# Attention scores as products of 64 rows in two row groups, with block keys of two heads instead of four

## The chip, the cores and the metric

The kernel runs on one core of a Trainium2 chip. The metric is the device time of one execution in microseconds (us). A difference of under about 0.2% can't be told from none.

## The reference, cut to what matters

The network embeds 32 images of 36 patches and 32 text tokens each into 32 sequences of 68 tokens with 256 features. Then come a relative-position attention (8 heads of 32 features), a feed-forward block with quantised weights, a causal attention and a mixture of experts. The change lies in the first attention alone:

```python
q = xh @ Wq + bq
k = xh @ Wk + bk
v = xh @ Wv + bv
p = pe @ Wp
content = jnp.einsum('bqhd,bkhd->bhqk', q + u_bias, k)
pos_score = jnp.einsum('bqhd,khd->bhqk', q + v_bias, p)
pos_score = _rel_shift(pos_score)
score = (content + pos_score) / jnp.sqrt(jnp.float32(e))
attn = jax.nn.softmax(score, axis=-1)
ctx = jnp.einsum('bhqk,bkhd->bqhd', attn, v).reshape(b, s, e)
return ctx @ Wo + bo
```

All data of this part are float32.

## The kernel before, in words

Features lie on the 128 partitions in two halves (`c` = 0 and 1); a half holds four heads of 32 features. The 32 sequences, called batches below, are handled in eight groups of four (`GB`). Each engine has its own program, and semaphores tie them together.

The order of the attention is written out by `batches` (L382): it counts steps, and at step s each engine runs a list of parts, each for batch s minus a lag of its own. For PE (L1585) a step is: `content` (lag 4), `first`, `transpose_p` (lag 5), `values` (lag 5), `position` (lag 0), `transpose_ctx` (lag 6), `context` (lag 5), `second`. The parts `first` and `second` (L391, L402) make the products of a whole group, spread over its four steps: at the first step the keys of half 0 and of half 1, at the second the next group's queries of half 0 and an output product, at the third the other output product and the queries of half 1, at the fourth nothing. Keys, queries, output products and the transposed context all use PSUM bank 0 in turn; `turns` (L412) numbers these uses, PE tells with `at_turn` that the bank is full, and ACT or DVE with `at_free` that it has been emptied.

Scores are made for all heads of a half at once. For the content, DVE empties bank 0 into the block keys `kbd` (`evac_ko`, L1096): for each of the four heads h of a half one `tensor_scalar` adds the bias and multiplies by a mask `hmask[:, h]`, which is 1 on the 32 partitions of that head and 0 on the others. So `kbd` holds for each batch 4 x 68 columns, block-diagonal over the 128 partitions. `content` (L1522) multiplies the queries of a half (128 rows, 68 columns) with these 272 columns, once for each half, into banks 4 and 5. `position` (L1554) does the same with `pbd`, the projected position encoding, block-diagonal over four heads of 69 columns, into banks 2 and 3.

ACT copies the position scores to SBUF (L757), and SP sends them to DRAM and back (L454, L447) with another row length, which makes the relative shift; three buffers take turns. DVE adds them to the content scores (`add_scores`, L1075), takes the maximum of each row (L1080), POOL subtracts it (L568), ACT takes the exponential (L735). PE transposes the weights of each head (`transpose_p`, L1545), ACT copies them (L751), `context` (L1562) multiplies them with the values, DVE divides by the sum (L1066, L1068), PE transposes the result (L1538), and two output products for a group (L1573) end in DVE (L1091). DVE works on the ternary weights of the next stage in between (L957 to L971).

A float32 product shows as two records on PE and two weight loads on PEld in the profile, a transpose as one of each. Three other lines serve as yardsticks: L1459 (text embedding, products of 34 rows), L1722 and L1739 (second attention, products of 16 rows; L1700 there has 128 rows), and the window of 462 to 476 us around the latter.

Of the kernel before, what the change touches and what calls it, by code (L numbers as in the profile page):

```python
# [31 lines left out]
ALU = mybir.AluOpType  # L32
# [6 lines left out]
S = S_IMG + S_TXT  # L39
NTOK = B * S  # L40
D = 256
C = D // P
# [10 lines left out]
TAB = S_TXT + 2  # L53
H, DH = 8, 32
HC = H // C
DEEP = 4
SCORE_LAG = 4
LAG = 6
SHIFTS = 3
SP1 = S + 1  # L60
FF = 1024
FJ = FF // P
GB = 4
GN = GB * S
# [33 lines left out]
def program(nc, a, out):  # L98

    ctx = ExitStack()  # L100
    with ctx:
# [48 lines left out]
        bk0 = sb("bk0", [P, 1])  # L150
        bv0 = sb("bv0", [P, 1])
        bo0 = sb("bo0", [P, C])
        hmask = sb("hmask", [P, HC])
# [14 lines left out]
        r = last_experts()  # L168
        patches = r.take([EG, KP, EGN])
        r = Region(tm_t, 0, TILES * D)  # L170
# [5 lines left out]
        r = Region(yT_t, 0, C * NTOK)  # L176
# [4 lines left out]
        r = Region(moe_w, RAW_SLOT * WE, (RAW_SLOT + 1) * WE)  # L181
# [20 lines left out]


        r = Region(tm_t, 0, TILES * D)
        kbd = [r.take([C, GB, HC * S]) for _ in range(2)]
        r = Region(moe_w, HEAD_SLOT * WE, (HEAD_SLOT + 1) * WE)
        qu = [r.take([C, GN]) for _ in range(3)]
        qv = [r.take([C, GN]) for _ in range(2)]
        ctxT = [r.take([C, GN]) for _ in range(2)]
        r = last_experts()  # L210
# [3 lines left out]
        pbd = r.take([C, HC * SP1])  # L214
# [4 lines left out]
        prT = r.take([H, S], parts=S)  # L219
        vaug = [r.take([H, DH + 1], parts=S) for _ in range(2)]  # L220
        rz = r.take([H], parts=S)
        mx = [r.take([H], parts=S) for _ in range(2)]
        r = Region(moe_w, DIAG_SLOT * WE, (DIAG_SLOT + 1) * WE)
# [4 lines left out]
        r = last_experts()  # L228
# [12 lines left out]
        r = Region(tm_t, TILES * D - JP * 2 * GB * (S + 2), TILES * D)  # L241
        uu = [r.take([2, GB, S + 2]) for _ in range(JP)]
        r = Region(tm_t, 0, TILES * D // 2)
        av = [r.take([2, GN]) for _ in range(2)]

        r = Region(moe_w, DIAG_SLOT * WE, (DIAG_SLOT + 1) * WE)
# [15 lines left out]
        r = Region(tm_t, 0, TILES * D)  # L262
# [13 lines left out]
        r = Region(yT_t, 0, C * NTOK)  # L276
# [25 lines left out]
        r = Region(yT_t, 0, C * NTOK)  # L302
# [9 lines left out]
        ps = ctx.enter_context(nc.psum_tensor("ps", [P, 8, PSUM_W], F32))  # L312
# [588 lines left out]
        def _(dve):  # L901

            n = [0]
# [31 lines left out]
            for c in range(C):  # L935
                ins = dve.tensor_scalar(posb[:, c], posb[:, c], bproj[:, c:c + 1], None, ALU.add)
# [117 lines left out]
            dve.wait_ge(at_wvops, C + 1)  # L1054
            for c in range(C):
                dve.tensor_tensor(bo_v[:, c:c + 1], ps[:, 6, c:c + 1], bo0[:, c:c + 1], ALU.add)
            dve.tensor_scalar(bqv[:, :], bqv[:, :], wsum[:, 0:1], None, ALU.add).then_inc(at_bias, 1)
            dve.wait_ge(at_bias, 1)

# [22 lines left out]
            def evac_ko(uses):  # L1082

                for use in uses:
                    what, g, c = use
                    if what == "q":
                        continue
                    dve.wait_ge(at_turn, turns[use] + 1)
                    if what == "out":
                        dst = hT[:, c, g * GN:(g + 1) * GN]  # L1090
                        dve.scalar_tensor_tensor(dst, ps[:, 0, 0:GN], bo_v[:, c:c + 1], dst, ALU.add,  # L1091
                                                 ALU.add).then_inc(at_free, 1)
                    else:
                        wait(dve, at_cps, GB * (g - 1))
                        for h in range(HC):
                            ins = dve.tensor_scalar(  # L1096
                                kbd[g % 2][:, c].rearrange("p b (h n) -> p b h n", h=HC)[:, :, h],
                                ps[:, 0, 0:GN].rearrange("p (b n) -> p b n", b=GB), bk0[:, 0:1], hmask[:, h:h + 1],
                                ALU.add, ALU.mult)
                        ins.then_inc(at_free, 1)  # L1100

# [343 lines left out]
        def _(pe):  # L1445
            pe.wait_ge(ld_emb, 64)
            for g in range(EG):
                pe.wait_ge(ld_patch[g], 16)
                for c in range(C):
                    m = g * C + c  # L1450
                    wait(pe, emb_out, m - 3)
                    for k in range(KP):
                        ins = pe.matmul(ps[:, m % 4, 0:EGN], wproj[:, k, c * P:(c + 1) * P],  # L1453
                                        patches[:, g, k], start=(k == 0), stop=(k == KP - 1))
# [62 lines left out]
            def content(b):  # L1517
                g = b // GB
                wait(pe, at_free, turns["k", g, 1] + 1)
                wait(pe, at_s, b)  # L1520
                for c in range(C):
                    ins = pe.matmul(ps[0:S, 4 + c, 0:HC * S], qu[g % 3][:, c, b % GB * S:(b % GB + 1) * S],  # L1522
                                    kbd[g % 2][:, c, b % GB], start=True, stop=True)
                ins.then_inc(at_cps, 1)

            def values(b):
# [22 lines left out]
            def position(b):  # L1549
                g = b // GB  # L1550
                wait(pe, at_free, turns["q", g, 1] + 1)
                wait(pe, at_posp, b)
                for c in range(C):
                    ins = pe.matmul(ps[0:S, 2 + c, 0:HC * SP1], qv[g % 2][:, c, b % GB * S:(b % GB + 1) * S],  # L1554
                                    pbd[:, c], start=True, stop=True)
                ins.then_inc(at_posps, 1)

            def context(b):
                pe.wait_ge(at_pT, b + 1)
                pe.wait_ge(at_v, b + 1)  # L1560
                for h in range(H):
                    ins = pe.matmul(ps[0:S, 1, h * (DH + 1):(h + 1) * (DH + 1)], prT[:, h], vaug[b % 2][:, h],  # L1562
                                    start=True, stop=True)
                ins.then_inc(at_ctxps, 1)

# [406 lines left out]
```

## Time and profile before

| | |
|---|---|
| median of three runs | 788.4 us (787.51 to 788.71) |
| profiled execution | 792.1 us, its span 790.2 us |
| PE, busy share of the span | 80% (633.8 us) |
| DVE / ACT / POOL | 51% / 34% / 18% |
| mean granted clock of TensorE | 0.879 of 2.4 GHz |
| attention stage | 62.7 to 264.9 us, a quarter of the span |

How to read the rows: a row of a timeline gives start and length in us, engine, line and operation, output and inputs, partitions x elements, how many records it merges (x), and in brackets the idle time of the engine before it and what ended it. Records of PE overlap, so the time of a block is read from the start of its row to the start of the next. A row of windows gives the stretch, its length, then busy us and instructions of PE, PEld, DVE, ACT and POOL, the granted clock (1.00 is 2.4 GHz, 0.50 is 1.2 GHz), the share of DMA and its GB/s. A row of waits gives who waited for whom, the sum in us, how often, and the longest. The chain of waits is the work that ended last, followed back from the end.

### The profile page before, as it was taken

Reading aid. Unit: us, or ns where it says so; the run is one execution under the profiler, and the core shown is the slowest. Engines: PE = TensorE matmul, PEld = TensorE weight load, DVE = VectorE, ACT = ScalarE, POOL = GpSimd, SP = SyncE. Lnnn points to the kernel's source line nnn. Section 1 sums busy time; section 2 is a strip of 40 time slices with the busy share of each in tenths; the row PEclk is TensorE's granted clock in tenths of the full one; section 3 lists DMA queues with packets and bytes.
Section 4 is the critical chain, followed back from the end, with each engine's and each line's share of the span. In section 5 each row is a group of like instructions: output and inputs, shape, how many; then the busy total and the mean of one; then the engine's idle time right before and its main releaser. Section 6 shows DMA issues by size and latency. Waiting matters only on the chain.

```text
span 790.2 us, 11604 instructions
## 1 busy us (share of the span) xinstructions
PE 633.8 (80%) x3552; PEld 459.4 (58%) x3553; DVE 401.1 (51%) x913; ACT 268.8 (34%) x589; POOL 146.2 (18%) x178
## 2 busy tenths in 40 slices
PE   4975788989897638899895499968049999999994
PEld 3752466666666326677674356658026767676763
DVE  5375566555564696988877722272202232323233
ACT  0054354554544227545442231133002222222220
POOL 1020231211224531111111500020620000000065
PEclk9986799999999659999998577765559999999998
DMA  9810333222232700000000670000210010101034
GB/s 344 288 71 8 56 60 60 57 56 56 55 58 60 300 0 1 1 0 1 1 2 0 264 322 0 0 0 1 73 60 27 28 40 27 40 27 40 27 114 160
DMA packets 51865, 54.99 MB, mean 70 GB/s; under 512 B 39516, under 2 KB 47358, under 8 KB 49632
## 3 DMA queue, kind: packets, MB, share of 16 engines
q1 hardware_dynamic: 49544, 48.44, 19.7%
q0 software_dynamic: 1920, 5.51, 2.2%
q10 hardware_dynamic: 360, 0.52, 0.2%
q8 instruction: 23, 0.38, 0.2%
q14 instruction: 18, 0.15, 0.1%
HBM read 35.76 MB, written 18.70 MB: 69 GB/s over the span
## 4 chain that ended last, share of the span: by engine, by line
PE 63%; DVE 17%; issue 9%; ACT 4%; POOL 3%; DMA 3%; DVEq 1%; SPq 0%; ACTq 0%; POOLq 0%
PE ps L1825 11%; PE ps L1846 11%; PE ps L1562 4%; DVE tm L1096 3%; PE ps L1453 3%; PE ps L1616 3%; PE ps L1554 3%; PE ps L1836 3%; PE ps L1573 2%; PE ps L1522 2%; POOL sorted_rows L644 2%; PE ps L1577 2%; PE ps L1700 2%; PE ps L1782 2%; PE ps L1545 2%
## 5 line engine op out<-in xcount | busy, mean ns | idle before, releaser
L1825 PE MATMUL ps<-moe_w,yT 128*128 x192 | 89.0, 607 | 0.6 <-ACT yT L869 0.6
L1846 PE MATMUL ps<-moe_w,yT 128*128 x384 | 86.9, 379 | 1.4 <-ACT yT L880 1.4
L1846 PEld LDWEIGHTS ps<-moe_w,yT 128*128 128x128 f32 x384 | 72.9, 190 | 21.3 <-issue 12.6
L1616 PE MATMUL ps<-tm,moe_w 128*128 128x272 f32 x288 | 71.2, 392 | 0.5 <-DVE tm L1155 0.5
L568 POOL TENSOR_TENSOR moe_w<-moe_w 68x544 f32<-68x544 f32 x32 | 38.6, 1207 | 136.3 <-DVE moe_w L1080 136.3
L1616 PEld LDWEIGHTS ps<-tm,moe_w 128*128 128x128 f32 x288 | 53.1, 189 | 11.1 <-DVE tm L1155 0.7
L1390 DVE COPY yT<-ps 128x512 f32<-128x512 f32 x24 | 16.6, 691 | 80.9 <-PE ps L1825 80.9
L1825 PEld LDWEIGHTS ps<-moe_w,yT 128*128 128x128 f32 x192 | 35.5, 195 | 37.0 <-issue 36.9
L657 POOL DMA_INDIRECT hT<-sorted_out,posu x17 | 16.2, 951 | 179.9 <-DMA sorted_out<-yT 175.0
L1404 DVE TENSOR_TENSOR yT<-ps,wi 128x256 f32<-128x256 f32 x24 | 10.2, 424 | 71.9 <-PE ps L1846 71.9
L869 ACT ACTIVATE yT<-ps 128x256 f32<-128x256 f32 x24 | 9.2, 385 | 102.8 <-PE ps L1814 102.8
L1562 PE MATMUL ps<-moe_w 68*68 68x33 f32 x512 | 37.8, 230 | 3.7 <-ACT moe_w L740 3.4
L1554 PE MATMUL ps<-moe_w 128*68 128x276 f32 x128 | 39.7, 437 | 0.8 <-ACT moe_w L757 0.8
L1096 DVE TENSOR_SCALAR tm<-ps,bk,hmask 128x272 f32<-128x272 f32 x64 | 31.4, 551 | 15.1 <-PE ps L1577 15.1
L1562 PEld LDWEIGHTS ps<-moe_w 68*68 68x68 f32 x512 | 35.9, 147 | 5.3 <-ACT moe_w L751 4.0
L792 ACT ACTIVATE moe_w<-ps,convb 128x272 f32<-128x272 f32 x48 | 23.4, 487 | 39.5 <-PE ps L1616 39.4
L1522 PE MATMUL ps<-tm,moe_w 128*68 128x272 f32 x128 | 35.9, 404 | 0.0
L751 ACT ACTIVATE moe_w<-ps 68x544 f32<-68x544 f32 x32 | 19.8, 620 | 44.3 <-PE ps L1545 44.3
L1453 PE MATMUL ps<-moe_w,tm 128*128 128x288 f32 x96 | 25.4, 430 | 11.5 <-DMA bproj<-in_b_proj 11.5
L874 ACT ACTIVATE yT<-ps 128x512 f32<-128x512 f32 x24 | 14.3, 597 | 59.1 <-PE ps L1825 59.1
L1396 DVE TENSOR_SCALAR yT<-ps,yT 128x128 f32<-128x128 f32 x96 | 27.0, 344 | 12.1 <-PE ps L1836 12.1
L880 ACT ACTIVATE yT<-ps,yT 128x128 f32<-128x128 f32 x96 | 27.4, 368 | 15.6 <-PE ps L1836 15.6
(222 smaller groups left out, 1214.6 us busy)
## 6 DMA issues: line engine op xcount, KB each, us to landing
moe_w<-in_moe_w SPq DMA_DIRECT2D x8, 2048.0 KB, 14.7
shift<-moe_w SPq DMA_DIRECT2D x32, 146.6 KB
moe_w<-shift SPq DMA_DIRECT2D x32, 144.5 KB
moe_w<-in_patches SPq DMA_DIRECT2D x4, 864.0 KB, 12.0
sorted_rows<-moe_w SPq DMA_DIRECT2D x3, 1024.0 KB, 9.9
sorted_out<-moe_w SPq DMA_DIRECT2D x3, 1024.0 KB, 11.4
yT<-sorted_rows SPq DMA_DIRECT2D x24, 128.0 KB, 2.1
sorted_out<-yT SPq DMA_DIRECT2D x24, 128.0 KB, 1.7
```

Source lines behind the costliest of these rows:

```text
L568: gp.tensor_tensor(sx[b % 2], sx[b % 2], mx[b % 2].unsqueeze(2).to_broadcast([S, H, S]), ALU.subtract).then_inc(at_sub, 1)
L880: ins = act.activation(hTm[:, j], ps[:, 2, j * P:(j + 1) * P], ACT.Relu, bias=b1s[par][:, j:j + 1])
L1096: ins = dve.tensor_scalar(kbd[g % 2][:, c].rearrange("p b (h n) -> p b h n", h=HC)[:, :, h], ps[:, 0, 0:GN].rearrange("p (b n) -> p b n", ...
L1396: ins = dve.tensor_scalar(hTm[:, j], ps[:, 3, (j - FJ // 2) * P:(j - FJ // 2 + 1) * P], b1s[par][:, j:j + 1], 0.0, ALU.add, ALU.max)
L1453: ins = pe.matmul(ps[:, m % 4, 0:EGN], wproj[:, k, c * P:(c + 1) * P], patches[:, g, k], start=(k == 0), stop=(k == KP - 1))
L1522: ins = pe.matmul(ps[0:S, 4 + c, 0:HC * S], qu[g % 3][:, c, b % GB * S:(b % GB + 1) * S], kbd[g % 2][:, c, b % GB], start=True, stop=True)
L1554: ins = pe.matmul(ps[0:S, 2 + c, 0:HC * SP1], qv[g % 2][:, c, b % GB * S:(b % GB + 1) * S], pbd[:, c], start=True, stop=True)
L1562: ins = pe.matmul(ps[0:S, 1, h * (DH + 1):(h + 1) * (DH + 1)], prT[:, h], vaug[b % 2][:, h], start=True, stop=True)
L1616: ins = pe.matmul(ps[:, CONV_BANKS[n % 2], 0:GN], diag[:, PE_CHUNKS.index(j), k], uu[j // 2][:, j % 2, :, k:k + S], start=(k == 0), stop=( ...
L1825: ins = pe.matmul(ps[:, half, :], xT[par][:, c * P:(c + 1) * P], moe_w[:, bass.ds(e * WE + c * FF + half * PSUM_W, PSUM_W)], start=(c == 0 ...
L1836: ins = pe.transpose(ps[:, 2 + j // 4, j % 4 * P:(j % 4 + 1) * P], h1[:, j * P:(j + 1) * P], ident[:, :])
L1846: ins = pe.matmul(ps[:, 4 + par, 0:D], hTm[:, j], moe_w[:, bass.ds(e * WE + C * FF + j * D, D)], start=(j == 0), stop=(j == FJ - 1))
```

## The change

Block keys hold two heads instead of four. A new mask `hmask2` is 1 on the heads 0 and 2 of a half in its first column and on the heads 1 and 3 in its second, so that the upper 64 partitions hold a block-diagonal pair of heads and the lower 64 another pair, side by side in the same 2 x 68 columns. `content` and `position` then make four products where there were two: for each half c the upper 64 rows (r = 0) and the lower 64 rows (r = 1), 136 and 138 columns each. Products of r = 0 write one bank and those of r = 1 the other, the two halves c beside each other. The heads therefore lie in the order (r, c, head of the pair) in all score tiles, and `context` picks the values' head by that index. DVE builds `hmask2` once, before the attention.

```diff
--- before.py
+++ after.py
@@ -53,6 +53,7 @@
 TAB = S_TXT + 2
 H, DH = 8, 32
 HC = H // C
+HR = HC // 2
 DEEP = 4
 SCORE_LAG = 4
 LAG = 6
@@ -202,7 +203,8 @@
 
 
         r = Region(tm_t, 0, TILES * D)
-        kbd = [r.take([C, GB, HC * S]) for _ in range(2)]
+        kbd = [r.take([C, GB, HR * S]) for _ in range(2)]
+        hmask2 = r.take([HR])
         r = Region(moe_w, HEAD_SLOT * WE, (HEAD_SLOT + 1) * WE)
         qu = [r.take([C, GN]) for _ in range(3)]
         qv = [r.take([C, GN]) for _ in range(2)]
@@ -1054,6 +1056,8 @@
             dve.wait_ge(at_wvops, C + 1)
             for c in range(C):
                 dve.tensor_tensor(bo_v[:, c:c + 1], ps[:, 6, c:c + 1], bo0[:, c:c + 1], ALU.add)
+            dve.wait_ge(consts, 10)
+            dve.tensor_tensor(hmask2, hmask[:, 0:HR], hmask[:, HR:HC], ALU.add)
             dve.tensor_scalar(bqv[:, :], bqv[:, :], wsum[:, 0:1], None, ALU.add).then_inc(at_bias, 1)
             dve.wait_ge(at_bias, 1)
 
@@ -1092,10 +1096,10 @@
                                                  ALU.add).then_inc(at_free, 1)
                     else:
                         wait(dve, at_cps, GB * (g - 1))
-                        for h in range(HC):
+                        for h in range(HR):
                             ins = dve.tensor_scalar(
-                                kbd[g % 2][:, c].rearrange("p b (h n) -> p b h n", h=HC)[:, :, h],
-                                ps[:, 0, 0:GN].rearrange("p (b n) -> p b n", b=GB), bk0[:, 0:1], hmask[:, h:h + 1],
+                                kbd[g % 2][:, c].rearrange("p b (h n) -> p b h n", h=HR)[:, :, h],
+                                ps[:, 0, 0:GN].rearrange("p (b n) -> p b n", b=GB), bk0[:, 0:1], hmask2[:, h:h + 1],
                                 ALU.add, ALU.mult)
                         ins.then_inc(at_free, 1)
 
@@ -1519,8 +1523,11 @@
                 wait(pe, at_free, turns["k", g, 1] + 1)
                 wait(pe, at_s, b)
                 for c in range(C):
-                    ins = pe.matmul(ps[0:S, 4 + c, 0:HC * S], qu[g % 3][:, c, b % GB * S:(b % GB + 1) * S],
-                                    kbd[g % 2][:, c, b % GB], start=True, stop=True)
+                    for r in range(2):
+                        half = slice(r * HR * DH, (r + 1) * HR * DH)
+                        ins = pe.matmul(ps[0:S, 4 + r, c * HR * S:(c + 1) * HR * S],
+                                        qu[g % 3][half, c, b % GB * S:(b % GB + 1) * S],
+                                        kbd[g % 2][half, c, b % GB], start=True, stop=True)
                 ins.then_inc(at_cps, 1)
 
             def values(b):
@@ -1551,15 +1558,19 @@
                 wait(pe, at_free, turns["q", g, 1] + 1)
                 wait(pe, at_posp, b)
                 for c in range(C):
-                    ins = pe.matmul(ps[0:S, 2 + c, 0:HC * SP1], qv[g % 2][:, c, b % GB * S:(b % GB + 1) * S],
-                                    pbd[:, c], start=True, stop=True)
+                    for r in range(2):
+                        half = slice(r * HR * DH, (r + 1) * HR * DH)
+                        ins = pe.matmul(ps[0:S, 2 + r, c * HR * SP1:(c + 1) * HR * SP1],
+                                        qv[g % 2][half, c, b % GB * S:(b % GB + 1) * S],
+                                        pbd[half, c, r * HR * SP1:(r + 1) * HR * SP1], start=True, stop=True)
                 ins.then_inc(at_posps, 1)
 
             def context(b):
                 pe.wait_ge(at_pT, b + 1)
                 pe.wait_ge(at_v, b + 1)
-                for h in range(H):
-                    ins = pe.matmul(ps[0:S, 1, h * (DH + 1):(h + 1) * (DH + 1)], prT[:, h], vaug[b % 2][:, h],
+                for n in range(H):
+                    h = n // HR % C * HC + n // HC * HR + n % HR
+                    ins = pe.matmul(ps[0:S, 1, h * (DH + 1):(h + 1) * (DH + 1)], prT[:, n], vaug[b % 2][:, h],
                                     start=True, stop=True)
                 ins.then_inc(at_ctxps, 1)
```

## Rows read from the trace of the kernel before

**Rows 1.** Windows over the attention stage.

```profile
66.60:83.60 17.00, 12.12 (x25) 5.77 (x25) 11.04 (x14) 4.48 (x9) 0.79 (x2) 0.50 0.10 20
...
83.60:93.90 10.30, 5.68 (x31) 3.54 (x30) 7.64 (x14) 2.54 (x5) 2.00 (x1) 1.00 0.34 61
93.90:100.70 6.80, 6.80 (x36) 4.97 (x35) 2.99 (x5) 2.62 (x6) 2.01 (x1) 0.50 0.32 62
100.70:118.80 18.10, 15.61 (x138) 11.54 (x137) 12.17 (x23) 10.23 (x24) 6.20 (x4) 1.00 0.34 60
118.80:228.10 109.30, 96.85 (x806) 72.84 (x806) 62.70 (x130) 53.65 (x119) 21.87 (x20) 1.00 0.30 57
```

**Rows 2.** Windows of five groups of four batches, 106.58 to 215.43 us: sum and mean.

```profile
sum 108.85, PE 96.42 PEld 72.24 DVE 62.98 ACT 54.05 POOL 22.77; mean PE 19.28 PEld 14.45 DVE 12.60 ACT 10.81 POOL 4.55
```

**Rows 3.** Timeline of PE in one group of four batches.

```profile
154.97 0.32 PE L1538 MATMUL ps<-ident,moe_w 68*128 68x68 f32 x2 [0.69 <-DVE tm L1096]
...
158.84 0.72 PE L1577 MATMUL ps<-yT,wq_bd 128*128 128x272 f32 x2 [1.14 <-DVE tm L1096]
...
163.37 1.08 PE L1522 MATMUL ps<-tm,moe_w 128*68 128x272 f32 x4
164.28 1.08 PE L1573 MATMUL ps<-moe_w 128*128 128x272 f32 x4
165.20 0.64 PE L1545 MATMUL ps<-ident,moe_w 68*68 68x68 f32 x8
165.68 0.38 PE L1530 MATMUL ps<-ident,yT 128*68 128x128 f32 x2
...
170.11 0.67 PE L1545 MATMUL ps<-ident,moe_w 68*68 68x68 f32 x8 [0.58 <-ACT moe_w L735]
```

**Rows 4.** Waits of PE in the same five groups.

```profile
PE ps L1577 <- DVE tm L1096: 5.7, 5, 1.1
PE ps L1538 <- DVE tm L1096: 3.5, 5, 0.7
```

**Rows 5.** Timeline of DVE and ACT in the group of rows 3.

```profile
152.87 1.96 DVE L1096 TENSOR_SCALAR tm<-ps,bk,hmask 128x272 f32<-128x272 f32 x4
...
168.65 0.49 ACT L766 ACTIVATE moe_w<-ps,bqv 128x272 f32<-128x272 f32 x1 [0.82 <-PE ps L1577]
...
169.41 0.65 ACT L735 ACTIVATE moe_w<-moe_w 68x544 f32<-68x544 f32 x1
```

**Rows 6.** Chain of waits at the start of the stage: start, us, what.

```profile
69.15 1.96 DVE tm L1096 x4
...
79.36 6.78 DMA moe_w<-shift
...
90.58 0.91 DVE tm L1096 x2
...
92.51 0.73 PE ps L1577 x2
```

**Rows 7.** Products of line L1459: duration min/median/max, first and last start.

```profile
L1459 PE MATMUL ps<-tm x8: 589/589/693, 36.9 to 40.0; 34*128 34x512 f32 x8
```

**Rows 8.** Timeline of PE around products of 16 rows.

```profile
467.69 1.18 PE L1739 MATMUL ps<-tm,pj 16*128 16x272 f32 x4
468.71 0.65 PE L1722 MATMUL ps<-tm 16*68 16x68 f32 x8
469.29 1.98 PE L1700 MATMUL ps<-tm,wqkv 128*16 128x272 f32 x4
```

**Rows 9.** Windows around the same products.

```profile
462.50:469.30 6.80, 6.80 (x70) 5.13 (x69) 1.62 (x5) 1.82 (x4) 0.00 (x0) 1.00 0.97 412
469.30:472.80 3.50, 3.50 (x15) 1.76 (x15) 0.86 (x3) 0.87 (x2) 0.00 (x0) 0.51 0.06 23
```

**Rows 10.** Timeline of PE at the lower clock.

```profile
97.27 2.06 PE L1522 MATMUL ps<-tm,moe_w 128*68 128x272 f32 x4
99.12 1.11 PE L1545 MATMUL ps<-ident,moe_w 68*68 68x68 f32 x8
```

## The prediction

> **What bounds the kernel now.** I read the windows over the attention stage first [rows 1], because the change lies in it alone. From 100.7 us on PE is busy for 86 to 89% of the time and its clock is granted in full (2.4 GHz). Before that the stage starts in jerks: PE is nearly half idle from 83.6 to 93.9 us, and the clock is at its lower level (1.2 GHz) from 66.6 to 83.6 and from 93.9 to 100.7 us. Five groups of four batches in the middle take the same time, 108.85 us together: 21.77 us each, 19.28 of them PE, against 12.60 of DVE and 10.81 of ACT [rows 2]. So a steady group has 2.5 us without PE, and a microsecond that PE saves is worth up to one.
>
> The timeline of PE in one group [rows 3] says where the 2.5 us lie: 0.69 us ahead of the context transposes (L1538) and 1.14 ahead of the next query product (L1577), both until the block keys (L1096) are done, and 0.58 ahead of the weights' transposes (L1545) until the exponential. The waits of five groups [rows 4] repeat the first two: 3.5 and 5.7 us, in five places each. DVE's timeline shows why [rows 5]: four L1096 instructions of 0.49 us fill 1.96 us, and PSUM bank 0, which keys, queries, transposes and output share, stays taken until the last. The chain of waits [rows 6] has the same instructions in the jerky start, four blocks from 69.15 to 90.58 us: two ahead of the first score transfer, which lands at 86.14, and two between it and the query product at 92.51.
>
> **Keys for two heads.** L1096 issues two instructions instead of four per half group, 32 less in all. A block lasts 0.98 us instead of 1.96. The first block of a group then ends at 152.87 + 0.98 = 153.85, and PE is ready for L1538 at 154.97 - 0.69 = 154.28: the 0.69 us go. The second frees bank 0 0.98 us earlier, and of the 1.14 us 0.16 are left, or more if the content products ahead of that wait get shorter. That is 1.67 us for each of the six groups of keys from 108 us on: 10.0 us. In the start four blocks lie on the chain: 4 x 0.98 = 3.9 us. Together **13.9 us saved**. The ends: all 32 instructions on the path, 32 x 0.49 = 15.7; and, if the start waits for its transfer anyway and ACT or POOL take over a little in each group, 8. The new mask is one tiny addition, under the 0.49 us of a 272-column instruction on the same engine, issued with the output bias, some 10 us before the first query product; its wait for the constants is one that PE has passed before its first token transposes. It costs nothing, or those 0.49 us if that cover is gone. Scores keep their banks and widths (272 and 276 columns in two banks), so evacuations, subtractions and all DMAs stay as they are; only the order of the heads in them differs, and the context product picks it up by its index.
>
> **Products of 64 rows.** A content block (L1522) is four records of 272 columns now and takes 0.91 us to the next product [rows 3]: 0.229 us a record. A position block is the same with 276. After the change a block is eight records of 136 or 138 columns, 0.115 us each. Ends: one after another, 8 x 0.115 = 0.92, no gain; both row groups side by side all the time, 0.46. Nothing in the trace runs two row groups together. The order of issue is two records of the upper rows, two of the lower, two of the upper, two of the lower; the two records of one product share their rows, so if order is kept, only the second record of a product can lie beside the first of the next. That is five lengths, 0.57 us, nearer to the lower end; I take it because rows and PSUM banks of the two groups are disjoint and nothing in the code orders them. The Trainium skill ("TensorEngine Tiling (Array Packing)", Key Properties) has different tiles load and multiply in parallel; no run here shows it.
>
> Loads: eight records of 34 rows x 512 columns start between 36.9 and 40.0 us [rows 7], 0.44 us apart, and 512 columns at the price above are 0.43; so a load hides behind the record before it, in the same rows. Eight loads of 68 columns are at most 0.06 us each (L1545's eight records take 0.48 us [rows 3]), 0.48 in all, and fit under 0.57. The Trainium skill ("TensorE: Matmul & The Clock Gate", Part 3) says that a load overlaps running products only where the row group differs. By that rule four loads of a block would lie bare, 0.24 us, the 0.15 us saved below would be 0.09 lost in each of 36 blocks, and the sum would give about 788; the trace disagrees, at L1459.
>
> Going from full depth to fewer rows and back costs something: the four 16-row records of L1739 take 1.02 us to the next line instead of 0.91, and the eight of L1722 behind them 0.58 instead of the 0.48 of L1545 [rows 3, 8]. So 0.10 us each way. A block comes to 0.57 + 0.20 = 0.77: 0.15 us saved. Of the eight blocks of a group two gain nothing: content ahead of L1577 (which waits for the keys) and content ahead of L1545 (which waits for the exponential; ACT comes to it only behind two query evacuations [rows 5], which nothing shortens). 6 blocks x 0.15 x 6 groups = **5.4 us saved**. Ends: all eight lengths in a row, 0.20 us lost in 56 blocks (eight vanish in the exponential's wait), 11.2 lost; full overlap, 0.26 saved in 48 blocks, 12.5.
>
> **The clock.** This part speaks against the change. From 462.5 us on PE has no idle time, and still the granted clock falls to its lower level at 469.3, right behind the 16-row products L1739 and L1722 [rows 8, 9]. In the attention stage the clock rose at 83.6 us [rows 1] behind query and position products of 128 rows, and at 100.7 behind position, context and content products. Position and content become half as deep. At the lower level four records of L1522 take 1.85 us instead of 0.91 [rows 10]. From the query product at 92.5 to 118.8 us, where the first output product comes, are 26.3 us, 6.8 of them at the lower level; their work at the full clock, without the waits of 2.4 us and with 0.15 saved in nine blocks, is 26.3 - 3.4 - 2.4 - 1.4 = 19.1 us. All of it at the lower level is 38.2, 11.9 more than now; all at the full level saves the 3.4 that it costs today. I take 6 lost, near the middle, since no row decides it. Later the output products (L1573) stay 128 deep, and I expect the clock to hold with them. The end of the stage, where no position products are left, gets one step at the lower level: a step's 4.82 us of PE twice, less 0.6 of waits that this fills, 4.2. **10 us lost** in all; ends: 3.4 saved, and with four steps more at the lower level 29 lost.
>
> **Sum.** -13.9 - 5.4 + 10 = -9.3 us. The profiled execution took 792.1 us (span 790.2 and 1.9 around it), 3.7 over the median 788.4; it would go to 782.8, the median to **779**.
>
> **Rivals.**
> 1. Full overlap, clock as now: -13.9 - 12.5 = -26.4, 762 us. For it: disjoint rows and banks. Against it: pairs of records with shared rows. The Trainium skill's page "TensorEngine Tiling (Array Packing)" (Theoretical Speedup) has up to twice the speed for 64 rows, which is this case. Chance 0.13.
> 2. Overlap as forecast, but the clock is lost in steady groups too, at the step with the exponential's wait, where PE idles and neither queries nor output products come: 11.9 in the start and four steps of 4.2 make 28.7, less 19.3 saved: +9.4, 798 us, slower. It decides from two such steps on. For it: rows 8 and 9. Against it: the clock of 1.00 through all of 118.8 to 228.1 us, with waits of 0.6 to 1.1 us in every group. Chance 0.20.
> 3. The two row groups run one after the other, clock as now: -13.9 + 11.2 = -2.7, 786 us. Chance 0.09.
> 4. One after the other, and half-deep products lose the clock: the 112.5 us of PE from 100.7 to 228.1 once more, less 14.9 of idle time, are up to 97 us; half of that gives 835 us. Chance 0.20.
>
> **Chances and range.** The forecast, 770 to 787 us, gets 0.38. Faster or slower counts from 0.2% on, 1.6 us, which is about what runs of this kernel can tell from no change. Faster: nearly all of the forecast, rival 1, half of rival 3: 0.54. Same: 0.09. Slower: rivals 2 and 4, little else: 0.37. The range of 760 to 812 holds the forecast, rivals 1 to 3 and the nearest part of rival 4; rival 4's rest lies beyond it. Since cases of both signs hold much, the forecast's own 770 to 787 stands beside it.
>
> **What would show it.** Right: L1096 x32 and no wait of L1538 for it; lower-row records of L1522 and L1554 that start before the upper-row record ahead of them has streamed, a block of 0.7 to 0.8 us; a clock of 1.00 through the steady groups, each about 21.77 - 1.67 - 0.9 = 19.2 us long. Wrong: eight records evenly 0.115 us apart (rivals 3, 4); a granted clock well under 1.00 between 118.8 us and the stage's end (rivals 2, 4); a wait of L1545 of no more than 0.58 us, for then content didn't get shorter.

## The result and the profile after

The changed kernel takes 796.8 us (median of 20 runs, 789.37 to 811.19), the kernel before beside it 791.06 (20 runs, 787.51 to 801.68). The ratio is 1.0051, 95% interval 1.0028 to 1.0073: **slower by 0.5%, about 4 us** (5.7 us between the two medians), where 779 us, some 9 us faster, was forecast. A ratio here leaves out runs over 1.5% above the fastest of their kernel; where that cuts into a kernel's own spread, the median of all runs is given too. The profiled execution of the change took 806.2 us (span 804.1), one of its longer ones.

TensorE's granted clock has a mean of 0.828 in that execution, against 0.879 before. Every run lists its mean clock, and the time goes with it: of the 20 runs the fastest has 0.850 at 789.37 us, the slowest 0.825 at 811.19. The runs of the kernel before that stand beside the experiments have 0.863 to 0.887, so every run of the change has lost some clock; where it is lost is read from the one profiled execution, and a median run (0.840) loses less. The windows over the attention stage, cut where the clock changes (stretch, length, busy us and instructions of PE, PEld, DVE, ACT and POOL, granted clock, DMA share, GB/s), answer to [rows 1]:

```profile
80.48:83.88 3.40, 1.61 (x16) 0.81 (x12) 0.51 (x1) 0.95 (x2) 0.00 (x0) 1.00 0.34 71
83.88:121.60 37.72, 35.81 (x231) 26.72 (x231) 18.71 (x32) 14.35 (x31) 10.20 (x6) 0.50 0.30 54
121.60:124.84 3.24, 3.24 (x15) 1.96 (x14) 1.02 (x3) 0.00 (x0) 0.00 (x0) 0.50 0.28 52
124.84:172.63 47.79, 43.68 (x469) 32.95 (x468) 25.20 (x52) 25.92 (x60) 10.92 (x10) 1.00 0.32 58
172.63:193.11 20.48, 20.47 (x116) 14.88 (x116) 7.66 (x16) 5.71 (x13) 2.18 (x2) 0.50 0.28 51
193.11:220.41 27.30, 24.80 (x274) 18.74 (x273) 13.82 (x28) 15.53 (x36) 6.55 (x6) 1.00 0.29 53
220.41:237.48 17.07, 17.07 (x108) 12.59 (x106) 6.74 (x15) 4.78 (x11) 2.18 (x2) 0.50 0.27 52
```

Before, the clock was full from 100.7 us to 254.3, as [rows 1] show up to 228.1 and these windows behind it:

```profile
228.10:254.30 26.20, 22.73 (x224) 18.23 (x223) 14.45 (x30) 11.55 (x27) 8.07 (x7) 1.00 0.22 41
254.30:264.90 10.60, 7.19 (x31) 4.68 (x28) 2.12 (x6) 1.28 (x4) 10.60 (x19) 0.50 0.92 376
```

Now it is at its lower level for all of 83.9 to 124.8 us, and twice more in the steady groups. PE is 95% busy in the first of these stretches and wholly busy in the other two: once there, the lower level stays although PE hardly pauses.

Two groups between, at the full clock, show what the change does without the clock; they answer to [rows 2]:

```profile
128.50:148.21 19.71, 18.09 (x196) 13.61 (x194) 10.64 (x22) 10.53 (x24) 4.37 (x4) 1.00 0.32 58
148.21:167.91 19.70, 18.09 (x195) 13.59 (x194) 10.64 (x22) 10.53 (x24) 4.37 (x4) 1.00 0.34 61
```

A group takes 19.7 us instead of 21.77 (forecast: 19.2). PE's waits in these two groups (sum, how often, longest), against [rows 4]:

```profile
PE ps L1552 <- ACT moe_w L737: 1.8, 2, 0.9
PE ps L1588 <- DVE tm L1100: 1.0, 2, 0.5
PE ps L1573 <- ACT moe_w L742: 0.5, 2, 0.2
```

The context transposes (L1545 now) wait for no keys any more. The query product (L1588) still waits 0.5 us instead of 1.14, the weights' transposes (L1552) 0.9 instead of 0.58 for the exponential, and the context (L1573) has a small new wait for the copy of the values (L742). The timeline of PE, from the first of these groups and then from the second, against [rows 3]:

```profile
132.44 1.15 PE L1573 MATMUL ps<-moe_w 68*68 68x33 f32 x16
133.52 0.68 PE L1528 MATMUL ps<-tm,moe_w 64*68 64x136 f32 x8
134.13 0.73 PE L1588 MATMUL ps<-yT,wk_bd 128*128 128x272 f32 x2
134.69 0.64 PE L1552 MATMUL ps<-ident,moe_w 68*68 68x68 f32 x8
...
150.91 0.39 PE L1537 MATMUL ps<-ident,yT 128*68 128x128 f32 x2
151.22 0.69 PE L1563 MATMUL ps<-moe_w 64*68 64x138 f32 x8
151.84 0.34 PE L1545 MATMUL ps<-ident,moe_w 68*128 68x68 f32 x2
152.15 1.15 PE L1573 MATMUL ps<-moe_w 68*68 68x33 f32 x16
```

The content block (L1528) takes 0.61 us to the next product, where four records took 0.91 to 0.95. Between its neighbours it saves less, for the products on both sides of it take longer to follow. From the context (L1573) to the weights' transposes (L1552) are 2.25 us here (132.44 to 134.69), against 2.37 before:

```profile
128.34 1.12 PE L1562 MATMUL ps<-moe_w 68*68 68x33 f32 x16
129.30 1.11 PE L1522 MATMUL ps<-tm,moe_w 128*68 128x272 f32 x4
130.25 0.62 PE L1577 MATMUL ps<-yT,wk_bd 128*128 128x272 f32 x2
130.71 0.64 PE L1545 MATMUL ps<-ident,moe_w 68*68 68x68 f32 x8
```

That is 0.12 us for this content block. With an output product on each side it is 0.05 (142.74 to 145.52, against 162.37 to 165.20 before). The single records of a content block, PE only (start in us, duration in ns), run in four pairs:

```
129.139 331    129.146 331
129.310 275    129.317 275
129.425 277    129.432 277
129.541 277    129.549 276
```

The trace doesn't name the rows of a record; since the records of 128-row products start one by one (0.23 us apart before, 0.12 apart in e9 below), one of each pair is taken to belong to the upper rows and one to the lower. They start 7 ns apart, and the pairs follow each other at 0.115 us. So the two row groups run side by side all the time: four lengths and not the forecast's five. The rest of the 0.61 us lies at the ends: 0.17 us to the second pair, for the first loads, and 0.21 from the last pair to the next product (in the block at 133.52). That is what the Trainium skill says ("TensorEngine Tiling (Array Packing)", Key Properties: tiles load and multiply in parallel), and this trace agrees. The Trainium skill's rule that a load overlaps running products only in another row group ("TensorE: Matmul & The Clock Gate", Part 3) would leave the later loads bare too; the even 0.115 us speak against it here.

The first fall of the clock in the steady groups, on PE's timeline:

```profile
170.11 0.67 PE L1552 MATMUL ps<-ident,moe_w 68*68 68x68 f32 x8 [0.88 <-ACT moe_w L737]
170.61 0.38 PE L1537 MATMUL ps<-ident,yT 128*68 128x128 f32 x2
170.93 0.69 PE L1563 MATMUL ps<-moe_w 64*68 64x138 f32 x8
171.55 0.34 PE L1545 MATMUL ps<-ident,moe_w 68*128 68x68 f32 x2
171.85 1.34 PE L1573 MATMUL ps<-moe_w 68*68 68x33 f32 x16
173.12 1.18 PE L1528 MATMUL ps<-tm,moe_w 64*68 64x136 f32 x8
174.23 1.27 PE L1588 MATMUL ps<-yT,wk_bd 128*128 128x272 f32 x2
```

It comes 2.5 us behind the exponential's wait; the next fall, at 220.4 us, does too (its wait of 0.88 ends at 217.76). In e1, e8 and e10 below each fall in the five steady groups comes within 3 us behind this wait as well, in e4 two of three. The wait alone doesn't bring a fall: the same 0.88 us at 130.70, 150.41 and 198.05 pass without one. From 172.6 us on a content block takes 1.11 us and not 0.61.

### The profile page after: what moved, and what is told of

Its sections match the earlier page's. It is cut to its first block, busy times and chain, and to the rows that moved or that the text cites. A ratio compares the mean times of both kernels' runs of the same rounds, so it can differ in the third digit from the quotient of the medians.

```text
span 804.1 us, 12085 instructions
## 1 busy us (share of the span) xinstructions
PE 659.6 (82%) x3808; PEld 481.2 (60%) x3809; DVE 387.0 (48%) x882; ACT 266.9 (33%) x589; POOL 145.4 (18%) x178
## 3 DMA queue, kind: packets, MB, share of 16 engines
q1 hardware_dynamic: 49544, 48.44, 19.3%
## 4 chain that ended last, share of the span: by engine, by line
PE 66%; DVE 14%; issue 8%; ACT 4%; POOL 3%; DMA 2%; DVEq 1%; SPq 0%; ACTq 0%; POOLq 0%
PE ps L1836 11%; PE ps L1857 10%; PE ps L1573 5%; PE ps L1457 3%; PE ps L1627 3%; PE ps L1584 3%; PE ps L1588 3%; PE ps L1847 3%; PE ps L1563 3%; PE ps L1552 2%; PE ps L1528 2%; POOL sorted_rows L646 2%; PE ps L1793 2%; PE ps L1711 2%; DVE moe_w L1204 1%
## 5 line engine op out<-in xcount | busy, mean ns | idle before, releaser
L1573 PE MATMUL ps<-moe_w 68*68 68x33 f32 x512 | 46.5, 254 | 3.5 <-ACT moe_w L742 3.5
L1573 PEld LDWEIGHTS ps<-moe_w 68*68 68x68 f32 x512 | 44.1, 175 | 6.0 <-ACT moe_w L753 4.5
L1825 PE MATMUL ps<-ident,yT 128*128 128x128 f32 x48 | 9.4, 279 | 27.1 <-DMA yT<-sorted_rows 27.1
L1552 PE MATMUL ps<-ident,moe_w 68*68 68x68 f32 x256 | 25.9, 257 | 5.4 <-ACT moe_w L737 5.4
L1552 PEld LDWEIGHTS ps<-ident,moe_w 68*68 68x68 f32 x256 | 22.2, 135 | 13.4 <-ACT moe_w L737 8.0
```

Of the source, the lines that this page charges most:

```text
L1552: ins = pe.transpose(ps[0:S, 6 + h // HC, h % HC * S:(h % HC + 1) * S], pr[b % 2][:, h], ident[0:S, 0:S])
```

## The experiments

The theory throughout is that half-deep products cost the granted clock and so hide what the change saves; the text of each run says what it and its rivals expect. One table serves for nearly all. The three stretches are read from the timeline of each profiled execution: first query product to first output product (the start), to the first output product of the sixth group (five steady groups), to the start of the last record of the output products (the end). These are single executions: those of the change and of e11 took 9 and 5 us more than their kernel's median, those of e2 and e3 7 and 4 us less. What lies outside the three stretches takes 589 to 597 us in all of them, 591.3 before and 592.9 in the change, so the large differences arise within the attention. Ratios are to the kernel before beside it.

| kernel | start | five groups | end | stage, us | median of all runs / before | ratio (95%) |
|---|---|---|---|---|---|---|
| before | 54.5 | 108.2 | 36.2 | 198.9 | | |
| the change | 57.2 | 112.8 | 41.1 | 211.2 | 796.8 / 791.06 | 1.0051 (1.0028 to 1.0073) |
| e3, keys only | 47.5 | 100.1 | 41.9 | 189.5 | 785.36 / 790.06 | 0.9950 (0.9922 to 0.9978) |
| e1, content only | 47.5 | 101.4 | 40.7 | 189.6 | 784.93 / 790.06 | 0.9945 (0.9919 to 0.9972) |
| e2, position only | 51.5 | 109.9 | 35.7 | 197.1 | 795.84 / 790.32 | 1.0026 (0.9983 to 1.007) |
| e4, products only | 62.3 | 126.1 | 41.5 | 230.0 | 822.92 / 790.06 | 1.0428 (1.0384 to 1.0472) |
| e5, added products | 49.4 | 98.0 | 42.4 | 189.9 | 787.07 / 790.06 | 0.9972 (0.995 to 0.9994) |
| e8, other order | 57.7 | 116.5 | 39.7 | 213.9 | 805.66 / 790.32 | 1.0189 (1.014 to 1.0238) |
| e9, position full rows | 48.6 | 100.5 | 41.8 | 190.9 | 785.43 / 790.61 | 0.9934 (0.9907 to 0.996) |
| e10, full rows in the start | 48.7 | 105.7 | 39.7 | 194.0 | 788.11 / 790.61 | 0.9958 (0.9932 to 0.9984) |
| e11, full rows later | 57.6 | 100.6 | 40.7 | 198.9 | 792.97 / 790.61 | 1.0023 (0.9991 to 1.0054) |

**Keys alone (e3).** The kernel before, with two of its four key instructions; half of the heads' scores are therefore not the reference's.

```diff
-                        for h in range(HC):
+                        for h in range(HC // 2):
```

> The kernel before with two of the four key instructions in each half group; the other two heads' blocks keep what lay in memory, so the scores of half the heads are not the reference's. All products are as before. Theory A: the keys' term alone, 10 to 14 us faster (ratio 0.982 to 0.988), clock at 1.00 from 101 us to the end of the stage, groups of 20.1 us. Theory B: other waits take the place of the keys' one, under 5 us faster (ratio 0.994 to 1.000).

Five groups shrink by 8.1 us, 1.62 each (forecast 1.67), and the start by 7.0 (forecast 3.9). But the end gets 5.7 us longer, and the runs give only 0.5%, 4 us, which is in theory B's range. No other wait of PE takes the keys' place in the steady groups, though, as that theory had it; the windows show where the clock went:

```profile
93.37:226.49 133.12, 125.29 (x1070) 94.80 (x1069) 71.81 (x146) 69.92 (x156) 30.22 (x26) 1.00 0.34 60
226.49:236.73 10.24, 9.56 (x45) 6.79 (x44) 3.65 (x8) 2.37 (x5) 2.18 (x2) 0.50 0.32 61
236.73:246.97 10.24, 7.50 (x83) 6.16 (x81) 4.53 (x9) 4.49 (x11) 4.98 (x5) 1.00 0.04 15
246.97:260.62 13.65, 10.68 (x43) 7.42 (x42) 5.56 (x15) 2.30 (x5) 9.83 (x17) 0.50 1.01 415
```

From 226 us to its end at 254.3 the stage has 10.24 and 7.3 us at the lower level here; the kernel before had 8.9 (254.3 to 263.2). This kernel has no product of 64 rows. The fall at 226.49 us comes 0.9 us behind the first context block that waits 0.73 us for ACT's copy of the values (225.63), when the position products have run out. In e1, e5 and e9 the end's fall comes there too, within 0.5 us. The kernel before has the same wait at 238.85 and keeps its clock to 254.3, so why the clock falls earlier behind faster groups was not settled.

**Keys and content of 64 rows (e1).** The change with the position products of before; ACT's copy puts the heads in order.

```diff
-                    for r in range(2):
...
+                    ins = pe.matmul(ps[0:S, 2 + c, 0:HC * SP1], qv[g % 2][:, c, b % GB * S:(b % GB + 1) * S],
+                                    pbd[:, c], start=True, stop=True)
```

> The change with its position part undone: keys of two heads and content of 64 rows stay, position products are again 128 rows deep, and the evacuation of position puts the heads into the changed order. Theory A (half-deep products lose the granted clock, and that alone eats the gain): with position back at full depth the clock is at 1.00 from about 105 to 250 us, steady groups last about 20 us, and the kernel is 10 to 18 us faster than before (ratio 0.977 to 0.987). Theory B (the gain is eaten by new waits and by going between depths, the clock matters little): between before and the change, ratio 0.998 to 1.005.

It beats both kernels, 0.9945, less than theory A and more than theory B expected, and differs from keys alone by nothing that can be measured. In the profiled execution the shorter content blocks are given back in the exponential's wait and in two short stretches at the lower level (122.7 to 126.1 and 163.6 to 167.0 us), so content of 64 rows may cost some clock as well.

**Position of 64 rows alone (e2).** The position block of the change in the kernel before; ACT's copy puts the heads back in their order.

```diff
                 for c in range(C):
-                    ins = pe.matmul(ps[0:S, 2 + c, 0:HC * SP1], qv[g % 2][:, c, b % GB * S:(b % GB + 1) * S],
...
+                    for r in range(2):
...
+                        ins = pe.matmul(ps[0:S, 2 + r, c * HR * SP1:(c + 1) * HR * SP1],
```

> The kernel before with position products of 64 rows alone; content and keys of four heads stay, and the evacuation puts the heads back into their order. Theory A: at the full clock the block gives next to nothing (0.9 us with the going to and fro, as before), and the depth that it lacks costs granted clock, above all in the start: 5 to 20 us slower than before (ratio 1.006 to 1.025). Theory B: same as before within 0.3%.

Inconclusive: 1.0026, with an interval on both sides of 1, is what theory B expects, and the median of all ten runs, four of them over 801 us, is 5.5 us over before's (1.007), which is what theory A expects.

**Products without the keys' gain (e4).** The change, with two more key instructions a block into memory that nobody reads.

```diff
-                        for h in range(HR):
+                        for h, to in ((0, kbd_x), (1, kbd_x), (0, kbd), (1, kbd)):
...
-                                kbd[g % 2][:, c].rearrange("p b (h n) -> p b h n", h=HR)[:, :, h],
+                                to[g % 2][:, c].rearrange("p b (h n) -> p b h n", h=HR)[:, :, h],
```

> The change with its gain on the keys taken away: each half group issues four key instructions again, two of them into memory that nobody reads. Products of 64 rows stay. Theory A: slower than the change by the keys' share and slower than before, 10 to 25 us (ratio 1.013 to 1.032), with the clock at its lower level for at least 80 us of the stage. Theory B: about the keys' few microseconds slower than the change, under 8 us over before, and the clock lost for no longer than in the change.

Worse than expected: 1.0428. The clock alternates through the steady groups:

```profile
88.54:132.91 44.37, 39.51 (x243) 29.16 (x244) 23.94 (x44) 14.37 (x31) 10.20 (x6) 0.50 0.28 52
132.91:160.22 27.31, 23.04 (x247) 17.26 (x246) 15.69 (x33) 13.71 (x31) 5.47 (x5) 1.00 0.28 53
160.22:184.11 23.89, 22.94 (x143) 17.01 (x141) 9.64 (x21) 7.69 (x17) 3.28 (x3) 0.50 0.21 43
```

So the shorter keys are worth 0.5% alone, and 3.8% (1.0428 against 1.0051, 30 us; 26 between the two medians) to a kernel with half-deep products. The waits that they remove cost a few us before; together with half-deep products they cost the clock.

**Work added (e5).** The change plus products of 128 rows whose results nobody reads: two of 240 columns ahead of the content block with the exponential's wait behind it, in each group, and six of 236 ahead of the fifth position block.

```diff
+                if b % GB == GB - 1:
+                    for c in range(C):
+                        pe.matmul(ps[0:S, 4 + c, HC * S:PSUM_W], qu[g % 3][:, c, b % GB * S:(b % GB + 1) * S],
+                                  kbd[g % 2][:, c].rearrange("p b n -> p (b n)")[:, 0:PSUM_W - HC * S], start=True, stop=True)
...
+                if b == GB:
+                    for n in range(6):
...
```

> The change plus products of 128 rows that nobody reads: two of 240 columns ahead of the last content block of each group, where PE waits 0.9 us for the exponential anyway, and six of 236 columns ahead of the position block of batch 4, where it waits 3 us for the keys. They add work and remove none. Theory A: the clock stays at 1.00 in the steady groups, groups last 19.7 us as in the undisturbed groups of the change, and the kernel is 10 to 20 us faster than before (ratio 0.975 to 0.987). Theory B: more work can't help, 0 to 5 us slower than the change (ratio 1.005 to 1.012).

More work, less time: 0.9972 against 1.0051, some 6 us. The clock is full from 105.67 to 214.90 us in one piece:

```profile
95.43:105.67 10.24, 10.06 (x62) 7.24 (x62) 4.56 (x8) 3.57 (x9) 2.01 (x1) 0.50 0.35 61
105.67:214.90 109.23, 104.14 (x1100) 78.28 (x1100) 60.30 (x124) 59.41 (x134) 25.74 (x23) 1.00 0.34 60
```

The gain is smaller than theory A expected (10 to 20 us under before, where 2 are measured), but its sign fits no theory of waits: to fill a wait with unread products shortens nothing by itself. What got shorter are the start (49.4 us against 57.2) and the five groups (98.0 against 112.8), where the clock is full for longer.

**Other order of issue (e8).** The change with both products of the upper rows issued ahead of both of the lower, in the content and in the position block alike.

```diff
-                for c in range(C):
-                    for r in range(2):
+                for r in range(2):
+                    for c in range(C):
```

> The change with the order of its four products per block turned round: both halves on the upper rows first, then both on the lower rows. Theory A (a record of the lower rows runs beside the second upper one only when it is issued next to it): one overlap instead of three, a block of seven lengths of 0.115 us, 0.80 to 0.85 us from the first record to the next product at the full clock instead of 0.62 to 0.67, and 3 to 15 us slower than the change. Theory B (the two row groups run side by side however they are issued): blocks as short as in the change, same time.

The longer block did not come: the records still start in pairs, 13 ns apart, and a block takes 0.62 to 0.63 us. Between these two orders of issue the overlap is the same. The two runs, 802.63 and 808.70 us, lie within the change's own spread, but only three of its 20 runs are as long; whether the order costs time is left open.

**Position with full rows (e9).** The plainest test: the position products keep number, columns, banks and order of the change, and take all 128 rows, half of which meet zeros.

```diff
-                        half = slice(r * HR * DH, (r + 1) * HR * DH)
+                        half = slice(0, P)
```

> The changed kernel, but the four position products of a batch run over all 128 rows (the other half of the rows meets zeros of the block-diagonal encoding), so that their number, columns, banks and the order of heads stay those of the change; the content products keep 64 rows. Theory A (half-deep position products cost the granted clock, and save next to nothing in the block): the run goes to the content-alone kernel, 0.990 to 0.998 of before; clean groups of 19.6 to 19.9 us as in the change; hardly any lower clock between 125 and 225 us; a position block of 0.92 us with eight records 0.115 us apart. Theory B (the loss comes from what else the change does to the scores: four small products in place of two, two heads of each half side by side in a bank): still 1.003 to 1.008.

As theory A had it: 0.9934, 1.2% (9 us) below the change, the lowest ratio of the kernels that leave nothing out, though not clear of e1's. One sign did not come: the five groups last 19.3 to 21.0 us and not 19.6 to 19.9, in part because the context transposes wait for the keys in some of them, up to 0.98 us. The windows and the timeline:

```profile
89.50:96.32 6.82, 5.54 (x34) 4.80 (x30) 4.07 (x6) 3.19 (x7) 3.52 (x2) 0.50 0.35 64
96.32:229.44 133.12, 120.10 (x1273) 101.28 (x1272) 71.19 (x145) 69.91 (x156) 30.21 (x26) 1.00 0.34 60
229.44:239.68 10.24, 9.24 (x62) 7.30 (x60) 4.12 (x9) 2.37 (x5) 2.18 (x2) 0.50 0.32 60
```

```profile
143.69 0.38 PE L1537 MATMUL ps<-ident,yT 128*68 128x128 f32 x2
143.91 1.10 PE L1563 MATMUL ps<-moe_w 128*68 128x138 f32 x8
144.85 0.29 PE L1545 MATMUL ps<-ident,moe_w 68*128 68x68 f32 x2
144.97 1.12 PE L1573 MATMUL ps<-moe_w 68*68 68x33 f32 x16
```

From the values (L1537) to the context (L1573) are 1.28 us here and 1.24 in the change (150.91 to 152.15). The block itself is 0.94 against 0.62, but 64 rows take 0.09 us more ahead of it (0.31 for 0.22) and 0.19 behind it (0.31 for 0.12). So 64 rows save 0.04 us a block, and the kernel loses 9 us. What it is in the 64 rows that costs it, these runs do not separate: besides the depth, the records run in pairs, for half the time, and the passages to and from the block grow.

**Where it is lost (e10, e11).** The same line, for the first ten batches only (e10, shown), and from the eleventh on only (e11, with `b >= 10`).

```diff
+                        half = slice(0, P) if b < 10 else slice(r * HR * DH, (r + 1) * HR * DH)
```

> The changed kernel with position products of 128 rows for the first ten batches only, that is until about the first output product; later ones keep 64 rows. Theory A with the forecast's split (6 us lost in the start): the first output product comes at 113 to 118 us instead of 121.6, the falls later in the steady groups stay possible, 0.997 to 1.003 of before. Theory C (the start alone decides, because it sets where the later steps fall): as good as full rows everywhere, 0.990 to 0.997. Theory D (the start costs nothing): 1.003 to 1.008, as the change.

> The changed kernel with position products of 128 rows from the eleventh batch on, so only the start has half-deep position products. Theory A with what the trace of the change shows (two falls of the clock in steady groups at about 4 us each): no fall between 125 and 225 us, the start as in the change (first output product at 119 to 123 us), 0.996 to 1.002 of before. Theory C (the start alone decides): 1.003 to 1.008. Theory D (the start costs nothing): as good as full rows everywhere, 0.990 to 0.997.

The ratios decide less than hoped: e10's lies in theory C's range, just under A's, and e11's between the ranges of A and C. Theory D falls. With a full-deep start the ratio goes from 1.0051 to 0.9958, 7 us; with full-deep later batches to 1.0023, 2 us, which is not clear of none by its interval; together 9, as e9 has it. So the start is the larger part, and theory C is not excluded by the runs. The traces are on theory A's side: between 97 and 225 us the lower level lies, but for the few us in which it ends, where the position products have 64 rows. In the profiled execution of e11 the start is as in the change and the steady groups hold the clock; in that of e10 it is the other way round:

```profile
88.97:129.93 40.96, 39.70 (x245) 29.44 (x245) 18.60 (x32) 14.35 (x31) 10.20 (x6) 0.50 0.30 55
129.93:239.15 109.22, 100.81 (x1083) 86.23 (x1081) 59.05 (x122) 58.85 (x132) 25.11 (x23) 1.00 0.33 59
```

```profile
93.83:121.14 27.31, 24.16 (x262) 19.77 (x262) 16.63 (x32) 14.70 (x33) 7.29 (x5) 1.00 0.34 60
121.14:138.20 17.06, 17.05 (x112) 12.65 (x109) 6.29 (x13) 6.23 (x14) 3.28 (x3) 0.50 0.34 61
138.20:189.40 51.20, 47.07 (x504) 35.50 (x503) 26.14 (x54) 27.64 (x63) 10.94 (x10) 1.00 0.33 59
```

**Two that told little (e6, e7).** To e1 and to e3, two unread products of 200 columns were added ahead of each of the last five context blocks, to hold the clock at the end; e6 has those of e5 ahead of the content blocks too.

```diff
+                if b >= 27:
+                    pe.wait_ge(at_posp, B)
+                    for n in range(2):
+                        pe.matmul(ps[0:S, 2 + n % C, 0:200], qv[(GROUPS - 1) % 2][:, n % C, 0:S], pbd[:, n % C, 0:200],
+                                  start=True, stop=True)
```

> The content-only version (keys of two heads, content of 64 rows, position of 128) plus products of 128 rows that nobody reads: two of 240 columns ahead of the last content block of each group and two of 200 columns ahead of each of the last five context blocks, where PE waits for ACT anyway. Theory A (the half-deep content and the idle end of the stage lose the clock): no stretch at the lower level between 105 us and the end of the last batch but one, all groups 19.7 us, and 3 to 8 us faster than the content-only version, ratio to before 0.984 to 0.991. Theory B (PE work added is time added): 2 to 5 us slower than the content-only version, ratio 0.997 to 1.001.

> The keys-only version (two of four key instructions left out, so half of the heads' scores are not the reference's) plus the same products ahead of the last five context blocks. Theory A: part of the keys' saving was lost again at the end of the stage, where the clock fell at 226 us; with the filler it holds to 245 us or later and 3 to 6 us come back, ratio to before 0.987 to 0.992. Theory B: 0 to 4 us slower than keys alone, ratio 0.995 to 1.000.

e6 came to 0.9948 (0.9921 to 0.9975), like e1 without them and outside both theories' ranges; in its profile the clock holds from 106.0 to 232.3 us and still falls in the end. e7 came to 0.9873 (0.983 to 0.9916), in theory A's range, but two of its six runs are over 792 us, and its median of all runs, 782.97 us, is only 2.4 under e3's. Whether the end can be held by added work stays open.

## Why the prediction was wrong

The measured parts, as ratios of 790 us: keys alone -4.0 us; content on top of them -0.4, which is none; position of 64 rows +9.2 (e9 to the change). They add up to 4.8, the change has 4.0, within the intervals. The forecast had -13.9, -5.4 and +10. So the clock's term was right in size, and what failed are the two savings: the keys' was counted as if the clock stood still beside it, and the products' price of a block was too low. That the clock's +10 was nearly met is in part luck, as its step below shows.

**The keys' step** failed in "10.0 us" and "3.9 us" as time off the end. The groups went nearly as forecast, 1.62 us each (in e3 L1538 waits for keys once in five groups, 0.48 us), and the start gained more. But the faster kernel has less of the full clock at the end of the stage: 5.7 us back in the profile of e3, for which the forecast had no term with the keys. That leaves 9.4 us between these two executions. The one of e3, 781.44 us, is 3.9 under its kernel's median and the one before 2.0 over its own, which takes the 9.4 near the 4 us of the runs; where the longer executions of e3 lose the difference no trace shows. Nor is the saving a number of its own: 4 us without half-deep products, some 30 with them.

**The products' step** had the overlap too small and yet the block too short. Content: 0.61 us where five lengths were to take 0.57, in four lengths with bare ends, and 0.22 for going to it and from it (forecast 0.20). That is 0.83 and not 0.77, and 0.12 us saved, or 0.05 between the output products, instead of 0.15. Half of the content blocks lie in front of waits, as the step said: 0.58 became 0.88 ahead of L1552, and 0.5 us are left ahead of L1588. Position: 0.62 for the block and 0.28 for going to and from it, so 0.04 to save, where the step had 0.15. A group gained 0.3 us over e3's 20.0 and not 0.9, and of the 1.8 us that this is over six groups 0.4 are left in the runs of e1.

**The clock's step** was right that the start is lost (7 us, forecast 6) and wrong at "Later the output products (L1573) stay 128 deep, and I expect the clock to hold with them": it fell at 172.6 and 220.4 us, each time behind the step with the exponential's wait. That is rival 2, with two such steps as its point of decision, and it came out on rival 2's side, slower; its price over the runs was smaller, 2 us instead of four steps of 4.2 (the profiled execution, one of the longer, has some 12 us more in five groups than e9's). The 4.2 forecast for the end aren't the position products' own: the end is some 5 us longer in e3, e1 and e9 too.

Rivals 3 and 4, one row group after the other, fell; rival 1's full overlap came, without its clock. Of the signs named ahead, "L1096 x32" came as x32 at L1100, the lower-row records did start early, the wait of L1545 (L1552 now) rose over 0.58, and "a granted clock well under 1.00 between 118.8 us and the stage's end" was the one that decided. The block of 0.61 us is under the 0.7 to 0.8 named, and a group of 19.7 us over the 19.2.

## What to carry to other kernels

Count what a change takes away from TensorE's clock in the same sum as what it takes off the path: here halving the rows of the position products cost 9 us, with the clock at its lower level for longer, and the overlap of two row groups saved 0.04 us a block. Before splitting a block into row groups, price the passage between depths from a timeline on both sides of the block; here a position block of 0.94 us between its neighbours had 0.04 us to gain. And try the parts of a change apart: here shorter keys and 64-row content with full-row position (e9) run 0.7% under the kernel before, and the change as a whole 0.5% over it.

## What was not expected of the hardware

The share of the time that PE is busy and its clock don't go together here: in e11 PE is busy for 39.70 of 40.96 us and stays at 0.50, while the groups behind, busy for 100.81 of 109.22 us, run at 1.00; in e9, whose position products have full rows from the start, the clock is full from 96.32 us on. Added work that nobody reads made a kernel 6 us faster. Two row groups overlap in both orders of issue that were tried (7 and 13 ns between the records of a pair). And the spread of runs was large: 22 us between the fastest and the slowest run of the change, 14 for the kernel before beside it, 8 for the ten runs of e9.
